# Convolution scores shifted on TensorE instead of transposed probabilities, with new instruction orders

## The chip, the cores and the metric

The kernel runs on one NeuronCore of a Trainium2 chip. The metric is the device time of one execution in microseconds (us); the kernel before took 2085.77 us, the median of 3 runs that lie between 2084.09 and 2086.56 us. In what follows TensorE is the matrix engine (PE in profiles, PEld for its weight loads), VectorE is DVE, ScalarE is ACT, GpSimd is POOL, and SyncE (SP) issues the DMAs.

## The reference

A batch of 32 graphs of 256 nodes with 384 features goes through two small graph networks, each of two layers, with a residual and a layer norm around each network. Cut to what matters here:

```python
# network 0, layers 0 and 1 (the kernel: l = 0, 1)
u = h_i . (W_left h_j) or h_i . (W_right h_j), by the side of the diagonal   # / sqrt(384)
p = exp(u) * adj;  attention = p / sum_j p
h = relu(layernorm(attention @ (h W_lin + b)))
# network 1, layers 0 and 1 (the kernel: l = 2, 3)
u = h_i . h_j / sqrt(384)
a = softmax_j(u) * adj;  attn = a / sum_j a
ctx = upper(attn) @ hl + diag(attn) * hs + lower(attn) @ hr     # hl, hs, hr: three linear maps of h
h = relu(layernorm(ctx) * g + beta)
```

In network 1 the matrix u is symmetric, because both of its factors are h; the probabilities are not, because each row i is shifted by its own maximum and divided by its own sum.

## The kernel before, in words

The 32 graphs are taken as 16 pairs; the two graphs of a pair are stream 0 and stream 1. Each stream goes through four layers, l = 0 and 1 (attention) and l = 2 and 3 (convolution). A matrix product in full precision is made of three products of float32r halves: each operand is split into `hi` (a cast, by ScalarE) and `lo` (operand minus hi, by VectorE), and TensorE does hi x hi, hi x lo and lo x hi.

What each engine does, and in which order, is written out by hand in `PROGRAMS` (line 38): one list of items `stage/layer/stream/part` for each engine, run once for each pair. A minus sign behind an item means that it belongs to the pair before, so the layers 2 and 3 of one pair run between the layers 0 and 1 of the next. Every engine runs its list strictly in order; a wait of one item holds up all behind it on that engine. Semaphores are counted by the ordinal of an item in a list (`GEMM_AT`, `TURN_AT` and so on, lines 147 to 159).

PSUM has eight banks. Four of them (`gemm_ps`) are used in rotation by the products of the list: the fifth product after one needs the bank that this one filled, and waits until VectorE or ScalarE has read it. Two banks are one buffer, `turn_ps`, with a single user at a time: whoever writes it waits for `turn_free`, which is raised when the last reader of the use before is done. Two are `ctx_ps`.

A stream of one pair in a convolution layer (l = 2, 3) goes like this:

- `score` (`score_convolution`, L456): 18 products of 256 columns into one bank of `gemm_ps`. The first products (hi x hi) need only the hi half of h; the rest wait for the whole split.
- `row_max` (DVE, L769): the row maxima, and one small operation that makes `-SCALE * max`.
- `score` on ACT (L642): two Exp activations of 256 columns with that bias, from the bank into `scores`; their sums are the softmax denominators. They free the bank.
- `mask_probs` (DVE, L779): the exps times the adjacency, as six 128x128 blocks in `work`: for each half of the rows the lower triangle and the upper triangle of its diagonal block, and its other block.
- `turn_probs` (PE, L467): six transposes of 128x128 into `turn_ps`.
- `turn_probs` on ACT (L651) and DVE (L951): the split of `turn_ps` into `probsT`, hi and lo.
- `context` (PE, L491): 18 products of 386 columns into `ctx_ps`.
- `value_left`, `value_self`, `value_right` (PE, L435): two products each, of 9 instructions of 384 columns. ACT writes the bias into the bank ahead of each (`seed`, L576); left and right are split into hi and lo (ACT L587, DVE L711), self is copied to `z` (ACT L636).
- `merge` (DVE, L907), a power on POOL (L1001), `norm` (ACT) and `turn` (PE L478, six transposes; ACT L606 in three chunks of relu and cast; DVE L724 in three chunks): the next layer's h.

In layers 0 and 1 the work is `project` (18 products of 256 columns), `value`, `score` (9 products of 384 columns for each half of the rows), `attend` (Exp on ACT; mask and split on DVE, L757), `context` (12 products), `norm` and `turn`; after layer 1 come the residual and an outer layer norm (`resid`, `stats`, `finish`).

An item of PE that reads the features of the next layer waits in `featured` (L406) for the whole split of `turn`. `context` waits until the values that it reads are split by DVE (`released`), and for the hi half of the probabilities at its start; the products with their lo half come last and wait in `split` (L504).

The adjacency and its transpose come from DRAM (`load_adj`, L314); `sym` is filled with the transpose and then, by one `copy_predicated` of 512 columns on DVE (L738), takes one triangle from the adjacency.

Of the kernel before, what the change touches and what calls it, by code (L numbers as in the profile page):

```python
# [7 lines left out]
I8 = mybir.dt.int8  # L8
# [20 lines left out]
TURN, TURN_PROBS, CONTEXT = "turn", "turn_probs", "context"  # L29
# [10 lines left out]
        context/2/0- value_self/2/1/1- value_self/2/1/0- value_left/2/1/0- value_right/2/1/0- turn/2/0-  # L40
        score/2/1- value_right/2/1/1- value_left/2/1/1- value_left/3/0/0- turn_probs/2/1- score/3/0-
        context/2/1- value_self/3/0/0- value_right/3/0/0- value_right/3/0/1- turn/2/1- value_left/3/0/1-
        value_self/3/0/1- score/3/1- turn_probs/3/0- value_self/3/1/1- context/3/0- value_left/3/1/1-
        value_right/3/1/1- project/0/0/1 value_left/3/1/0- turn_probs/3/1- project/0/0/2 value_right/3/1/0-
        project/0/0/0 value_self/3/1/0- score/0/0/0 value/0/0/0 context/3/1- value/0/0/1 score/0/0/1 value/0/1/1
        project/0/1/1 context/0/0 project/0/1/2 project/0/1/0 turn/0/0 value/0/1/0 score/0/1/0 score/0/1/1
        project/1/0/0 project/1/0/2 context/0/1 project/1/0/1 value/1/0/1 turn/0/1 score/1/0/0 score/1/0/1
        value/1/0/0 project/1/1/0 context/1/0 project/1/1/1 project/1/1/2 value/1/1/0 score/1/1/0 score/1/1/1
        turn/1/0 value/1/1/1 score/2/0 context/1/1 value_right/2/0/0 value_self/2/0/0 value_left/2/0/1
        value_right/2/0/1 turn_probs/2/0 value_left/2/0/0 value_self/2/0/1 turn/1/1  # L50
    """,
    "act": """
        seed_value_left/3/0/0- score/2/1- value_right/2/1/1- value_left/2/1/1- value_left/3/0/0-
        seed_value_right/3/0/0- turn_probs/2/1- seed_value_self/3/0/0- seed_value_right/3/0/1- score/3/0-
        seed_value_left/3/0/1- value_self/3/0/0- seed_value_self/3/0/1- norm/2/1- value_right/3/0/0- turn/2/1-
        value_right/3/0/1- seed_value_self/3/1/1- value_self/3/0/1- value_left/3/0/1- seed_value_left/3/1/1-
        turn_probs/3/0- seed_value_right/3/1/1- value_self/3/1/1- score/3/1- turn/in/0 value_left/3/1/1-
        seed_value_left/3/1/0- value_right/3/1/1- project/0/0/1 value_left/3/1/0- seed_value_right/3/1/0-
        project/0/0/2 turn_probs/3/1- value_right/3/1/0- seed_value_self/3/1/0- project/0/0/0 seed_value/0/0/0
        value_self/3/1/0- finish/3/0- turn/in/1 seed_value/0/0/1 seed_value/0/1/1 value/0/0/0 value/0/0/1  # L60
        attend/0/0 project/0/1/1 value/0/1/1 seed_value/0/1/0 norm/0/0 project/0/1/2 project/0/1/0 turn/0/0
        finish/3/1- value/0/1/0 attend/0/1 seed_value/1/0/1 project/1/0/0 project/1/0/2 norm/0/1 project/1/0/1
        value/1/0/1 seed_value/1/0/0 turn/0/1 value/1/0/0 attend/1/0 project/1/1/0 project/1/1/1
        seed_value/1/1/0 project/1/1/2 seed_value/1/1/1 value/1/1/0 finish/1/0 turn/1/0 attend/1/1 value/1/1/1
        seed_value_self/2/0/0 seed_value_right/2/0/0 score/2/0 value_right/2/0/0 seed_value_right/2/0/1
        seed_value_left/2/0/1 value_self/2/0/0 seed_value_left/2/0/0 value_left/2/0/1 seed_value_self/2/0/1
        turn_probs/2/0 value_right/2/0/1 value_left/2/0/0 finish/1/1 value_self/2/0/1 seed_value_self/2/1/1
        turn/1/1 seed_value_right/2/1/0 seed_value_left/2/1/0 seed_value_self/2/1/0 value_self/2/1/1 norm/2/0
        value_left/2/1/0 value_self/2/1/0 seed_value_right/2/1/1 value_right/2/1/0 seed_value_left/2/1/1
        turn/2/0  # L70
    """,
    "dve": """
        value_right/2/1/0- score/2/1- turn/2/0- mask/2/1- value_left/2/1/1- value_right/2/1/1- turn_probs/2/1-
        value_left/3/0/0- score/3/0- merge/2/1- mask/3/0- value_right/3/0/0- turn/2/1- value_right/3/0/1-
        value_left/3/0/1- score/3/1- turn_probs/3/0- mask/3/1- turn/in/0 value_left/3/1/1- merge/3/0-
        value_right/3/1/1- norm/3/0- value_left/3/1/0- project/0/0/1 resid/3/0- project/0/0/2 stats/3/0-
        value_right/3/1/0- turn_probs/3/1- project/0/0/0 score/0/0/0 value/0/0/0 turn/in/1 merge/3/1-
        score/0/0/1 value/0/0/1 attend/0/0 norm/3/1- context/0/0 value/0/1/1 norm/0/0 resid/3/1- stats/3/1-
        project/0/1/1 project/0/1/2 project/0/1/0 turn/0/0 score/0/1/0 value/0/1/0 score/0/1/1 attend/0/1
        project/1/0/0 context/0/1 project/1/0/2 norm/0/1 project/1/0/1 score/1/0/0 value/1/0/1 turn/0/1  # L80
        score/1/0/1 value/1/0/0 attend/1/0 project/1/1/0 context/1/0 norm/1/0 project/1/1/1 resid/1/0
# [975 lines left out]
```

## Time and profile before

| | before |
|---|---|
| median of 3 runs | 2085.77 us |
| the profiled execution | 2085.27 us, its span 2083.5 us |
| PE busy | 2041.2 us, 98% of the span |
| DVE busy | 1506.8 us, 72% |
| ACT busy | 1059.9 us, 51% |
| POOL busy | 207.3 us, 10% |
| TensorE's granted clock, mean | 0.997 |

Busy time is the time in which at least one instruction of the engine is under way. Matmuls overlap each other: one of 384 columns lasts 0.34 us in the records, yet the next starts after some 0.175 us. So what a matmul costs is read from the distance between the starts, not from its duration.

### The profile page before, as it was taken

What the parts mean: (1) busy time and instruction counts of PE and PEld (TensorE: products, weight loads), DVE (VectorE), ACT (ScalarE), POOL (GpSimd) and SP (SyncE); (2) the same over time, 40 slices, a digit from 0 to 9 for tenths busy, and PEclk for the clock granted to TensorE, in tenths of its full rate; (3) what the DMA queues carried; (4) which work ended last, traced back from release to release, by engine and by line L of the source; (5) the groups of instructions that cost most, each with busy time, mean ns of one, the idle gap of its engine ahead of it and who ended that gap; (6) DMA issues with size and microseconds to landing.
All of it is one profiled execution on the core that took longest, in us unless ns stands there. A gap on an engine that the chain in (4) does not pass through costs nothing.

```text
span 2083.5 us, 36228 instructions
## 1 busy us (share of the span) xinstructions
PE 2041.2 (98%) x13252; PEld 1999.2 (96%) x13252; DVE 1506.8 (72%) x4173; ACT 1059.9 (51%) x2309; POOL 207.3 (10%) x427
## 2 busy tenths in 40 slices
PE   7999999999999999999999999999999999999996
PEld 7999999999999999999999999999999999999996
DVE  6867677676777767777677776767767677676776
ACT  5564544546454454544545545455464544546454
POOL 0101001010010100101010110110101001010010
PEclk9999999999999999999999999999999999999999
DMA  6110010100101010010100101001010010101100
GB/s 205 54 50 20 24 46 16 54 16 31 39 16 54 16 46 24 17 54 24 39 24 16 54 24 47 16 22 56 16 52 18 24 47 16 54 16 31 39 1 16
DMA packets 62255, 74.70 MB, mean 36 GB/s; under 512 B 3840, under 2 KB 61824, under 8 KB 61952
## 3 DMA queue, kind: packets, MB, share of 16 engines
q1 hardware_dynamic: 62080, 72.37, 10.7%
q8 instruction: 109, 1.79, 0.3%
q14 instruction: 66, 0.54, 0.1%
HBM read 59.77 MB, written 12.58 MB: 35 GB/s over the span
## 4 chain that ended last, share of the span: by engine, by line
PE 90%; DVE 7%; issue 2%; ACT 1%; DMA 1%; DVEq 0%; POOL 0%; SPq 0%; ACTq 0%; POOLq 0%
PE gemm_ps L381 67%; PE ctx_ps L381 17%; PE turn_ps L488 4%; PE turn_ps L473 2%; DVE arena L868 1%; DVE small L806 1%; DVE arena L843 1%; DVE arena L857 1%; DVE scores L762 1%; DVE arena L791 1%; DVE val L711 0%; DMA x_mid<-w_dram 0%; ACT val L587 0%; DVE probsT L765 0%; DVE probsT L788 0%
## 5 line engine op out<-in xcount | busy, mean ns | idle before, releaser
L381 PE MATMUL gemm_ps<-w_hi,hT 128*128 128x384 f32 x3072 | 847.1, 341 | 4.8 <-ACT gemm_ps L582 4.8
L381 PEld LDWEIGHTS gemm_ps<-w_hi,hT 128*128 128x128 f32 x3072 | 562.9, 188 | 8.3 <-issue 8.3
L381 PE MATMUL gemm_ps<-w_lo,hT 128*128 128x384 f32 x1536 | 519.0, 338 | 0.0
L381 PE MATMUL gemm_ps<-hT,w_hi 128*128 128x256 f32 x2304 | 420.0, 283 | 7.2 <-DVE hT L720 7.2
L381 PEld LDWEIGHTS gemm_ps<-hT,w_hi 128*128 128x128 f32 x2304 | 362.5, 189 | 8.0 <-issue 7.9
L381 PE MATMUL gemm_ps<-hT,w_lo 128*128 128x256 f32 x1152 | 325.8, 283 | 0.0
L1001 POOL TENSOR_TENSOR small<-small,exps 128x2 f32<-128x2 f32 x192 | 142.6, 743 | 1705.8 <-DVE small L925 866.9
L582 ACT COPY gemm_ps<-bias_rows 128x384 f32<-128x384 f32 x512 | 243.6, 488 | 119.4 <-DVE val L711 73.6
L381 PEld LDWEIGHTS gemm_ps<-w_lo,hT 128*128 128x128 f32 x1536 | 288.8, 188 | 0.0
L381 PE MATMUL ctx_ps<-val,probsT 128*128 128x386 f32 x1344 | 282.6, 341 | 4.9 <-DVE probsT L765 4.7
L381 PEld LDWEIGHTS ctx_ps<-val,probsT 128*128 128x128 f32 x1344 | 234.3, 189 | 11.9 <-DVE probsT L765 8.3
L587 ACT CAST proj<-gemm_ps 128x512 fp32r<-128x512 f32 x192 | 112.7, 587 | 239.6 <-PE gemm_ps L381 238.7
L711 DVE TENSOR_TENSOR val<-gemm_ps,val 128x384 fp32r<-128x384 f32 x256 | 141.2, 552 | 122.8 <-ACT val L587 122.8
L381 PEld LDWEIGHTS gemm_ps<-hT,w_lo 128*128 128x128 f32 x1152 | 217.8, 189 | 0.0
L381 PE MATMUL gemm_ps<-proj,hT 128*128 128x384 f32 x1152 | 216.3, 339 | 0.7 <-ACT proj L587 0.7
L587 ACT CAST val<-gemm_ps 128x384 fp32r<-128x384 f32 x256 | 122.8, 480 | 179.8 <-PE gemm_ps L381 178.9
L381 PEld LDWEIGHTS gemm_ps<-proj,hT 128*128 128x128 f32 x1152 | 202.2, 189 | 0.9 <-ACT proj L587 0.9
L711 DVE TENSOR_TENSOR proj<-gemm_ps,proj 128x512 fp32r<-128x512 f32 x192 | 128.9, 684 | 39.3 <-ACT proj L587 37.5
L381 PE MATMUL gemm_ps<-hT 128*128 128x256 f32 x1152 | 154.2, 286 | 0.0
L381 PE MATMUL ctx_ps<-val_r,probsT 128*128 128x386 f32 x576 | 143.9, 340 | 4.5 <-DVE val_r L711 3.0
L381 PEld LDWEIGHTS gemm_ps<-hT 128*128 128x128 f32 x1152 | 144.7, 191 | 2.5 <-DVE hT L723 2.4
L806 DVE BATCH_NORM_STATS2 small<-arena 128x6 f32<-128x384 f32 x256 | 129.7, 548 | 2.5 <-issue 0.2
(91 smaller groups left out, 2369.4 us busy)
## 6 DMA issues: line engine op xcount, KB each, us to landing
x_in<-x_dram SPq DMA_DIRECT2D x32, 384.0 KB, 3.2
out_dram<-arena SPq DMA_DIRECT2D x32, 384.0 KB, 2.4
arena<-xT_dram SPq DMA_DIRECT2D x30, 384.0 KB, 3.2
adj<-adj_dram SPq DMA_DIRECT2D x32, 256.0 KB, 2.7
adjT<-adjT_dram SPq DMA_DIRECT2D x32, 256.0 KB, 3.0
sym<-adjT_dram SPq DMA_DIRECT2D x32, 256.0 KB, 3.7
x_mid<-w_dram SPq DMA_DIRECT2D x28, 192.0 KB, 2.4
arena<-w_dram SPq DMA_DIRECT2D x8, 192.0 KB, 5.0
```

The costliest lines, as they stand in the source:

```text
L381: ins = nc.tensor.matmul(out, st, mv, start=(fresh and done == 0), stop=(done == len(first + last) - 1), skip_group_check=not fresh)
L473: last = nc.tensor.transpose(turn_out(b), work[s][:, tile(b)], ident[:, :])
L488: last = nc.tensor.transpose(turn_ps[:, c * S + r * P:c * S + (r + 1) * P], src[:, r, tile(c)], ident[:, :])
L582: nc.scalar.copy(gemm_ps[k % GEMM_BANKS][:, 0:D], bias_rows[:, SEEDED[item[0]](item[1]), :])\
L587: nc.scalar.copy(dst, product_of(i, item)[:, 0:width]).then_inc(hi_done, 1)
L711: vec.tensor_tensor(lo, gemm_ps[k % GEMM_BANKS][:, 0:width], hi, ALU.subtract)\
L762: step(vec.tensor_tensor(blocks_flat(scores[s]), blocks_flat(scores[s]), blocks_flat(adjT[s]), ALU.mult))
L791: vec.tensor_tensor(p[:, r, 0:2, :], e_diag.unsqueeze(1).to_broadcast([P, 2, P]), tri, ALU.mult)
L806: step(vec.bn_stats(stats(s, r), src(r)))
L843: ins = vec.scalar_tensor_tensor(z[s][:, r, :], src(r), mean(s, r), ln_rows[:, l // 2, 0, :], ALU.subtract, ALU.mult)
L857: step(vec.scalar_tensor_tensor(z[s][:, r, :], z[s][:, r, :], col(s, RS + r, 1), ln_rows[:, l // 2, 1, :], ALU.mult, ALU.add))
L1001: gp.tensor_tensor(dst, src, exponent, ALU.pow).then_inc(pow_done, 1)
```

## The change

**Convolution scores.** `score_convolution` now writes `turn_ps`, not a bank of `gemm_ps`, and therefore waits for `turn_free` of the use before at its very start. `row_max` makes one small operation more (the negated maxima, float32r, in `maxima`), then `-SCALE * max`, and then a new operation of 256 columns: the identity times the negated maxima, twice side by side, into the hi half of `probsT`. ACT still does the two Exp activations with sums, but their output goes to `work` and is not used: only the sums are. A new PE item `shift` multiplies a matrix of ones with the two diagonal matrices and adds the result to the scores that stand in `turn_ps`, so that column i gets minus the maximum of row i. As u is symmetric, the shifted matrix is the transpose of the row-shifted one. A new ACT item `attend/2` and `attend/3` is one Exp of 512 columns from `turn_ps` into `scores`, and frees `turn_ps`. `mask_probs` multiplies with the transposed adjacency and its triangles. The six transposes are gone; the split into hi (`probs`, ACT) and lo (`probs`, DVE) reads `work` in SBUF.

**Products and whole splits.** Because `score` in layer 2 writes the buffer that `turn` of layer 1 has just filled, it can't start before the whole split of that buffer is read; before, its hi x hi products could.

**Smaller parts.** POOL's four triangle selections of a stream are now made out of `adjT` into `adj`, at an item `mask`, once DVE has read the diagonals. `sym` is filled from a third DRAM array that already holds the right triangle outside the diagonal blocks, so the 512-column `copy_predicated` becomes two of 128 columns. `merge` adds the row sums in two operations of one column instead of one of two. The load of the next pair's transposed x waits until DVE has read `work`, where it waited for the transposes.

**Orders.** All four lists of `PROGRAMS` are replaced. The multiset of values, projects, contexts and turns is the same.

```diff
             def score_convolution(i, item):
                 _, l, s, _ = item
-                out = bank(i, item)
+                if TURN_AT[i, item]:
+                    pe.wait_ge(turn_free, TURN_AT[i, item])
+                out = turn_ps[:, 0:BANK]
...
-            def turn_probs(i, item):
-                _, l, s, _ = item
-                pe.wait_ge(probs_ready, i * 4 + 2 * (l - 2) + s + 1)
-                if TURN_AT[i, item]:
-                    pe.wait_ge(turn_free, TURN_AT[i, item])
-                for b in range(6):
-                    last = nc.tensor.transpose(turn_out(b), work[s][:, tile(b)], ident[:, :])
...
+            def shift_scores(i, item):
+                _, l, s, _ = item
+                pe.wait_ge(shift_ready, i * 4 + nth(item) - 4 + 1)
+                pe.wait_ge(sums_done, i * 4 + nth(item) - 4 + 1)
+                for r in range(ROWS):
+                    last = nc.tensor.matmul(turn_ps[:, r * S:(r + 1) * S], ones[:, :], probsT[s][:, 0, 0:S],
+                                            start=False, stop=True, skip_group_check=True)
+                last.then_inc(shifted, 1)
...
+                elif stage == ATTEND and l >= 2:
+                    act.wait_ge(shifted, i * 4 + n - 4 + 1)
+                    nc.scalar.activation(scores[s][:, :, :].rearrange("p r j -> p (r j)"), turn_ps[:, 0:BANK],
+                                         ACT.Exp, scale=SCALE).then_inc(turn_free, 1)
...
             def row_max(i, item):
...
-                vec.tensor_scalar(col(s, NMAX), col(s, MAXV), -SCALE, None, ALU.mult).then_inc(max_ready, 1)
+                step(vec.tensor_scalar(maxima[:, s, :], col(s, MAXV), -1.0, None, ALU.mult))
+                settle()
+                vec.tensor_scalar(col(s, NMAX), maxima[:, s, :], SCALE, None, ALU.mult).then_inc(max_ready, 1)
+                at = probsT[s][:, 0, 0:S].rearrange("p (r j) -> p r j", r=ROWS)
+                vec.tensor_tensor(at, ident[:, :].unsqueeze(1).to_broadcast([P, ROWS, P]),
+                                  maxima[:, s, :].unsqueeze(2).to_broadcast([P, ROWS, P]), ALU.mult)\
+                   .then_inc(shift_ready, 1)
```

The new orders around the turn from one layer to the next, as far as the prediction speaks of them (a minus sign: of the pair before; the end of a list is followed by its start, one pair on):

```python
# PE
"... project/1/0/0 context/0/1 score/1/0/0 score/1/0/1 value/1/0/1 value/1/0/0 turn/0/1 context/1/0"
"project/1/1/2- project/1/1/1- project/1/1/0- value/1/1/0- score/1/1/0- turn/1/0- score/1/1/1- value/1/1/1-"
"score/2/0- context/1/1- value_self/2/0/1- value_self/2/0/0- value_left/2/0/1- shift/2/0- value_right/2/0/0-"
"value_left/2/0/0- turn/1/1- value_right/2/0/1- score/2/1- context/2/0- shift/2/1- ..."
"... context/3/0- score/3/1- value_self/3/1/0- value_right/3/1/0- value_left/3/1/1- shift/3/1-"
"value_self/3/1/1- value_right/3/1/1- project/0/0/2 project/0/0/0 project/0/0/1 value_left/3/1/0- ... context/3/1-"
# DVE
"... context/0/1- norm/0/1- score/1/0/0- score/1/0/1- attend/1/0- value/1/0/1- value/1/0/0- turn/0/1-"
"context/1/0- norm/1/0- ... score/1/1/0- turn/1/0- score/1/1/1- value/1/1/0- value/1/1/1- attend/1/1- score/2/0-"
"context/1/1- norm/1/1- resid/1/1- stats/1/1- finish/1/1- mask/2/0- turn/1/1- value_right/2/0/0- ..."
"... merge/3/0- value_left/3/1/1- mask/3/1- norm/3/0- value_right/3/1/1- probs/3/1- ... resid/3/0- value_left/3/1/0- ..."
# ACT
"... seed_value/1/0/1 norm/0/1 seed_value/1/0/0 attend/1/0 value/1/0/1 value/1/0/0 turn/0/1 ..."
```

At the same place the kernel before has, on PE: `context/0/1 project/1/0/1 value/1/0/1 turn/0/1 score/1/0/0 score/1/0/1 value/1/0/0 project/1/1/0 context/1/0`.

## Rows read from the trace of the kernel before

**Rows 1.** The page: busy us, share of the span and instructions of each engine.

```profile
PE 2041.2 (98%) x13252; PEld 1999.2 (96%) x13252; DVE 1506.8 (72%) x4173; ACT 1059.9 (51%) x2309; POOL 207.3 (10%) x427
```

**Rows 2.** Windows: stretch, length, busy us of each engine, PE clock, DMA share, GB/s.

```profile
960.00:1087.80 127.80, 127.15 (x830) 124.77 (x829) 93.16 (x259) 65.19 (x142) 12.78 (x26) 1.00 0.10 32
2040.00:2083.50 43.50, 27.87 (x166) 26.30 (x164) 26.86 (x81) 16.64 (x36) 4.77 (x8) 0.91 0.05 19
```

**Rows 3.** Waits of PE, whole span: total us, times, longest us.

```profile
PE turn_ps L473 <- DVE arena L793: 5.0, 16, 0.4
PE ctx_ps L381 <- DVE probsT L765: 4.7, 16, 1.6
PE ctx_ps L381 <- DVE val_r L711: 3.0, 16, 0.2
```

**Rows 4.** Groups of instructions by shape, PE: count, busy us, mean ns, idle before.

```profile
L473 PE MATMUL turn_ps<-ident,arena 128*128 128x128 f32 x384 | 53.2, 275 | 5.0 <-DVE arena L793 5.0
```

**Rows 5.** Timeline of PE: start us, us, engine, line, operation, count.

```profile
1003.47 2.40 PE L381 MATMUL gemm_ps<-hT 128*128 128x256 f32 x18
1005.70 0.34 PE L381 MATMUL gemm_ps<-w_hi,hT 128*128 128x384 f32 x1
...
1010.45 0.82 PE L473 MATMUL turn_ps<-ident,arena 128*128 128x128 f32 x6
1011.02 2.40 PE L381 MATMUL gemm_ps<-hT 128*128 128x256 f32 x18
```

**Rows 6.** Groups of instructions by shape, DVE and ACT.

```profile
L711 DVE TENSOR_TENSOR val<-gemm_ps,val 128x384 fp32r<-128x384 f32 x256 | 141.2, 552 | 122.8 <-ACT val L587 122.8
L755 DVE TENSOR_TENSOR scores<-gemm_ps,sym 128x256 f32<-128x256 f32 x128 | 54.3, 424 | 4.4
L738 DVE COPY_PREDICATED sym<-from_adj,adj 128x512 f32<-128x512 int8 x32 | 23.7, 740 | 0.0
L777 DVE TENSOR_SCALAR small<-small 128x2 f32<-128x2 f32 x64 | 10.8, 169 | 2.2
L641 ACT ACTIVATE scores<-scores 128x512 f32<-128x512 f32 x64 | 40.5, 633 | 65.3 <-DVE scores L755 65.2
L605 ACT CAST hT<-turn_ps 128x768 fp32r<-128x768 f32 x32 | 25.7, 804 | 10.4 <-PE turn_ps L488 10.4
L723 DVE TENSOR_TENSOR hT<-turn_ps,hT 128x768 fp32r<-128x768 f32 x32 | 30.6, 958 | 19.1 <-ACT hT L605 19.1
```

**Rows 7.** Timeline, DVE and PE, from the last score of layer 1, stream 0, to its context.

```profile
1087.69 0.29 DVE L753 COPY_PREDICATED gemm_ps<-take_side,gemm_ps 128x128 f32<-128x128 int8 x1
...
1090.81 0.69 DVE L767 TENSOR_TENSOR probsT<-scores,probsT 128x512 fp32r<-128x512 f32 x1
1090.83 0.48 PEld L381 LDWEIGHTS ctx_ps<-val,probsT 128*128 128x128 f32 x3 [0.35 <-DVE probsT L765]
```

**Rows 8.** Timeline, a turn in chunks: its transposes, and its last split on DVE.

```profile
1021.27 1.05 PE L488 MATMUL turn_ps<-ident,arena 128*128 128x128 f32 x6
...
1024.47 0.76 DVE L728 TENSOR_TENSOR hT<-arena,hT 128x256 fp32r<-128x256 f32 x2 [0.34 <-ACT hT L617]
```

**Rows 9.** Timeline after context/1/1: its last statistics, a mask, the activation that ends finish/1/1.

```profile
1109.42 0.56 DVE L806 BATCH_NORM_STATS2 small<-ctx_ps 128x6 f32<-128x384 f32 x1 [0.41 <-PE ctx_ps L381]
...
1114.55 0.28 DVE L788 SCALAR_TENSOR_TENSOR probsT<-scores,ident 128x128 fp32r<-128x128 f32 x1
...
1116.17 0.16 DVE L800 SCALAR_TENSOR_TENSOR small<-small 128x2 f32<-128x2 f32 x1
...
1119.20 0.71 ACT L591 ACTIVATE x_mid<-arena,small 128x384 f32<-128x384 f32 x1
```

**Rows 10.** Timeline, the end of the run: last transposes, last context, last activations.

```profile
2060.01 0.82 PE L473 MATMUL turn_ps<-ident,arena 128*128 128x128 f32 x6
...
2067.37 0.60 PE L381 MATMUL ctx_ps<-val_r,probsT 128*128 128x386 f32 x2 [1.49 <-issue]
...
2079.39 1.30 ACT L591 ACTIVATE arena<-arena,small 128x384 f32<-128x384 f32 x2 [10.31 <-POOL small L1004]
```

More of the change, by code:

```diff
@@ L61 @@
[L61 to L70, printed above, removed]
+        turn/2/0- probs/2/1- value_left/2/1/0- value_right/2/1/0- seed_value_left/3/0/0- value_self/2/1/0-
@@ new lines @@
+        project/1/1/2 seed_value/1/1/0 project/1/1/1 project/1/1/0 finish/1/0 seed_value/1/1/1 value/1/1/0
+        turn/1/0 attend/1/1 value/1/1/1 seed_value_self/2/0/1 seed_value_right/2/0/0 seed_value_left/2/0/1
+        seed_value_self/2/0/0 value_self/2/0/1 score/2/0 seed_value_left/2/0/0 attend/2/0 value_left/2/0/1
+        value_self/2/0/0 seed_value_right/2/0/1 value_right/2/0/0 finish/1/1 value_left/2/0/0 turn/1/1 probs/2/0
+        value_right/2/0/1 seed_value_right/2/1/1 seed_value_self/2/1/0 score/2/1 attend/2/1
@@ L71 @@
+        seed_value_left/2/1/1 value_right/2/1/1 seed_value_right/2/1/0 norm/2/0 value_left/2/1/1
+        seed_value_left/2/1/0 seed_value_self/2/1/1
     """,
     "dve": """
[L73 to L81, printed above, removed]
@@ L82 @@
-        project/1/1/2 stats/1/0 finish/1/0 value/1/1/0 score/1/1/0 score/1/1/1 turn/1/0 value/1/1/1 attend/1/1
-        score/2/0 context/1/1 norm/1/1 value_right/2/0/0 resid/1/1 mask/2/0 stats/1/1 value_left/2/0/1
-        turn_probs/2/0 finish/1/1 value_left/2/0/0 value_right/2/0/1 turn/1/1 merge/2/0 value_left/2/1/0
+        project/1/0/2- project/1/0/1- project/1/0/0- context/0/1- norm/0/1- score/1/0/0- score/1/0/1-
+        attend/1/0- value/1/0/1- value/1/0/0- turn/0/1- context/1/0- norm/1/0- resid/1/0- project/1/1/2-
@@ new lines @@
+        stats/1/0- project/1/1/1- project/1/1/0- finish/1/0- score/1/1/0- turn/1/0- score/1/1/1- value/1/1/0-
+        value/1/1/1- attend/1/1- score/2/0- context/1/1- norm/1/1- resid/1/1- stats/1/1- finish/1/1- mask/2/0-
+        turn/1/1- value_right/2/0/0- value_right/2/0/1- value_left/2/0/0- value_left/2/0/1- probs/2/0-
+        score/2/1- merge/2/0- mask/2/1- value_right/2/1/1- value_left/2/1/1- turn/2/0- value_left/2/1/0-
+        value_right/2/1/0- probs/2/1- score/3/0- merge/2/1- mask/3/0- value_left/3/0/0- value_right/3/0/1-
@@ new lines @@
+        probs/3/0- value_left/3/0/1- value_right/3/0/0- turn/2/1- score/3/1- turn/in/0 value_right/3/1/0-
+        merge/3/0- value_left/3/1/1- mask/3/1- norm/3/0- value_right/3/1/1- probs/3/1- project/0/0/2
+        project/0/0/0 project/0/0/1 resid/3/0- value_left/3/1/0- stats/3/0- score/0/0/0 turn/in/1 score/0/0/1
+        value/0/0/0 attend/0/0 value/0/0/1 merge/3/1- context/0/0 project/0/1/0 norm/0/0 norm/3/1- value/0/1/0
+        resid/3/1- project/0/1/2 stats/3/1- project/0/1/1 turn/0/0 value/0/1/1 score/0/1/0 score/0/1/1
```

163 lines of the change are left out of this document (86 added, 77 removed).

## The prediction

> **What bounds the kernel now.** I read the page first. PE is busy for 98% of the span, DVE for 72% and ACT for 51% [rows 1], so the time is what PE has to issue plus the gaps in it. The windows show one pair of graphs, 127.8 us long, at full clock: PE busy for 127.15, DVE for 93.2, ACT for 65.2 [rows 2]. DVE and ACT have room in sum. The waits of PE, third, show how little is left: 5.0, 4.7 and 3.0 us, each over 16 places, so 12.7 us in 16 pairs or 0.8 a pair [rows 3]. To each of these three waits belongs another 0.17 us or so that the records hide, because the matmul before it still counts as busy (0.34 us recorded, 0.175 from start to start); that makes about 1.3 us of real waiting a pair. The gain of any change is therefore bounded: PE's own work, read from distances between starts, and those 1.3 us.
>
> The distances [rows 5]: 18 products of 256 columns take 1003.47 to 1005.70, 2.23 us, 0.124 each. Three values of 9 products take 1005.70 to 1010.45, 4.75, so 1.58 each and 0.176 a product. The six transposes take 1010.45 to 1011.02, 0.57 us.
>
> **PE's work.** Removed: four groups of six transposes a pair, 4 x 0.57 = 2.3 us. Added: four shifts of two products of 256 columns, 4 x 2 x 0.124 = 1.0 us. Everything else on PE keeps its count. That is -1.3 us a pair and -21 us over 16 pairs. The group's row gives the mean transpose 275 ns [rows 4], which is a latency, not a price: 6 x 0.275 would be 1.65 us, three times the 0.57 that the next product has to wait. The Trainium skill, "TensorE: Matmul & The Clock Gate", Part 4, puts a transpose in a kernel's context at about 275 ns, and the trace's duration agrees with it; taken as a price it would say 105 us removed instead of 37, and the estimate would be near 2000 us. I go by the distance between starts.
>
> With the transposes goes their wait, 5.0 us in 16 places [rows 3] and the hidden part. The other two waits of rows 3 belong to places that the new order rearranges, so I take the whole 1.3 us off and count the new order's waits afresh.
>
> **DVE, ACT and the rest.** A convolution layer of a stream gets, on DVE, one small operation (0.169) and one of 256 columns (0.424, the nearest row), and one more small one in merge: 0.76 us, 3.0 a pair; the symmetric mask saves 2 x (0.74 - 2 x 0.29) = 0.3 [rows 6, 7]. So 93 goes to about 96 of 127.8. ACT gets four Exps of 512 columns, 2.5 us a pair [rows 6]. Both are hidden in sum; bounds: nothing, or 5.5 us a pair if all of it stood in PE's way. I take what the places below give. The mask's POOL work and DMA changes keep their sizes; the DMA share is 0.10 [rows 2], so a load started 2 us later is hidden, at the worst once a pair. I take 0.
>
> **The waits of the new order.** I followed the lists from handover to handover, with these durations, looking for the places where PE's cover is shorter than what it waits for.
>
> A. End of the list: score/1/0/1, value, value, turn/0/1, context/1/0, then project/1/1/2. Before the context, PE has two values and a turn behind the score: 2 x 1.58 + 0.57 = 3.7 us. DVE must by then have done the score, attend with both halves, and the two value splits that stand behind it. From the last score's first copy at 1087.69 to the start of the context at 1090.83 are 3.1 us, up to the hi half [rows 7]. In the new order DVE's copy can start 0.2 us after PE's score; some 2.8 to 3.1 us to hi; 0.7 for lo [rows 7]; two splits with gaps, 1.1 [rows 6]: 4.8. PE waits 1.1 us. The context takes 12 x 0.176 = 2.1. Then project/1/1/2 needs the whole split of turn/0/1: the fastest turn in chunks takes from its first transpose at 1021.27 to its last split at 1024.47 + 0.76 = 1025.23, 4.0 us [rows 8]. Turn and context cover only 2.7 of it, but the 1.1 us wait has covered the rest. So A costs 1.1 us in either way; without the first wait the second would be 1.3. Before, two scores and a value stood behind turn/0/1, 4.7 us.
>
> B. context/1/1: after score/1/1/1 PE has a value and score/2/0, 1.58 + 2.16 = 3.7 us. Here turn/1/0's split (0.96 on DVE [rows 6]), score and both value splits stand ahead of attend: hi is ready at about 4.2. 0.5 us.
>
> C. turn/1/1: cover from context/1/1's end is three values, the shift, two values: 8.1 us. The chain runs from 1109.42 to 1119.20 + 0.71 = 1119.91 [rows 9], 10.5 us, with a mask (1114.55 to 1116.33, 1.8) and a value split of 0.5 [rows 6] in between that the new DVE list no longer has there, so 8.2; its start is 0.3 later, behind row_max. 8.5, so 0.4 us.
>
> D. score/2/1 must now find turn_ps free, so it waits for turn/1/1's whole split. The hi cast (0.80) and the lo (0.96, behind mask/2/0) stand against one value of 1.58 [rows 5, 6]. 0.6 us. This is where "whole splits" costs; at score/2/0 a score and a value cover it.
>
> The other handovers come out covered, some by 0.3 us or less (context/3/0, the shift of 2/1, the bank for project/0/0/0). A to D are 2.6 us in full. PE's own small restarts inside their covers (some 0.1 us each after a change of item) are absorbed by a wait, so I take 2.1.
>
> **Ends of the run.** The last pair has no next pair to fill in. Before, PE goes from the last transposes at 2060.01 to the last context at 2067.37, with 1.49 us of waiting there, and 12 us of DVE, POOL and ACT work end it [rows 10]. Between the two PE has 0.57 and two values, 3.7 us of work, so 3.6 us of waits. In the new order the last context waits for the split of value_left/3/1/0, and DVE has merge/3/0, a split, the mask, norm/3/0, another split, probs/3/1 and resid/3/0 ahead of it. Counted from the end of context/3/0, DVE is done with the split in front of these at 6.6 us and with them and value_left/3/1/0 at some 17.3 (splits 0.55, probs 0.96, mask 1.8, and about 6.5 for the three others); PE has 2.2 + 6 x 1.58 + 0.25 = 11.9 of work, so 5.4 us of waits. That is +2 us, once. The first 40 us wait for weights in both orders: 0, with 3 us either way.
>
> **Sum.** A pair: -2.3 + 1.0 - 1.3 + 2.1 = -0.5 us. Times 16: -8; ends: +2. The profiled execution took 2085.27 and becomes 2079. It lies 0.5 below the median shown, which I leave out. A measurement here can tell about 0.2%, 4 us, from no change.
>
> **The rivals.**
> 1. The whole saving arrives. PE's real waits stay at 1.3 a pair, because my chains are some tenths too long at each place. For it: the order of before has only 0.8 us of waits on record [rows 3], and DVE has 30 us of room [rows 2]. Against: A is two waits deep, and one of them rests on rows 8 alone. -21 and 0 to +2 at the end: 2065. Chance 0.26.
> 2. It cancels. A to D cost their full 2.6, nothing absorbed: -2.3 + 1.0 - 1.3 + 2.6 = 0.0 a pair, and +2 at the end: 2087. Chance 0.20.
> 3. Slower. The single turn_ps decides. In the list around score/2/0 it is held from the score over a context of 2.1, three values and the shift to the last Exp: 2.2 + 2.1 + 4.75 + 0.25 + 0.6 = 9.9 us [rows 5, 6]. A transposed block held it for 0.57 + 0.80 + 0.96 and gaps, 2.5. Where a score or a turn comes up late, all behind it on PE slips, and DVE hands the delay on to the next row_max. It decides from 1.3 us a pair of waits beyond those of before; with 0.4 us at two of the thin covers beside the 2.6 it is +0.8 a pair, +13, and +2 at the end: 2100. Against: PE's first use of turn_ps behind the shift is two values later. Chance 0.17.
> 4. Transposes cost what they last [rows 4]. Then 4 x 1.65 = 6.6 goes and 1.0 comes, 5.6 a pair, near 2000. The starts in rows 5 speak against it: the next product begins 0.57 us after the first transpose. Chance 0.01.
>
> My forecast has 0.36. No change reaches down to 2081 on the profiled execution's scale, so some 0.23 of it is faster and 0.13 within. With rivals 1 and 4 that is 0.50 faster. Of rival 2, 0.09 is within and 0.11 above; with rival 3 that is 0.22 within and 0.28 slower. The range reaches down to 2060, past rival 1, and up to rival 3 at 2100. The forecast's own range is 2071 to 2086.
>
> **What would show it.** Right: the PE group of six transposes from work gone, and two products of 256 columns into turn_ps at 0.12 apart; a pair of about 127.3 us; PE waits at the context of layer 1, stream 0, for a value split of DVE (about 1 us, 16 times), at score/2/1 for a split of turn_ps, and at turn/1/1 for the finish. DVE near 1550 us, ACT near 1100. Wrong for rival 1: none of these waits above 0.2. For rival 3: shifts or scores that wait for ACT's Exp, and DVE full in front of them. What would make it wrong at all: a shift product that costs more than 0.124, or a first pair that waits longer for its weights.

## The result and the profile after

The kernel after takes 2057.22 us, the median of four runs (2056.04 to 2059.21); the kernel before took 2085.91 beside it (2084.09 to 2086.56). The ratio is 0.9863, with a 95% interval of 0.985 to 0.9877. The time is 22 us under the forecast of 2079, and 3 us below the range of 2060 to 2100. The prediction was wrong. Faster was its likeliest outcome, and that came; the size did not. The step that failed most is what it took as the gaps of the order before: it counted PE's recorded waits and held all shorter gaps for equal in both kernels.

The page of the kernel after, busy time of each engine, answers to [rows 1]; its windows over one pair in the middle, to [rows 2].

```profile
PE 2004.7 (97%) x12996; PEld 1976.4 (96%) x12996; DVE 1537.7 (75%) x4398; ACT 1090.4 (53%) x2373; POOL 201.6 (10%) x425
```

```profile
960.00:1085.80 125.80, 124.67 (x815) 123.24 (x814) 95.00 (x273) 67.05 (x146) 12.50 (x26) 1.00 0.10 32
```

A pair takes 125.8 us instead of 127.8. PE's busy time falls by 36.5 us, DVE's rises by 31, ACT's by 30: both a little less than costed (1550 and 1100 were forecast). So the loss of room on DVE and ACT is not what decides.

PE's waits over the whole span, total, count and longest, answer to [rows 3].

```profile
PE ctx_ps L391 <- DVE val L725: 13.8, 17, 1.3
PE gemm_ps L391 <- DVE hT L734: 7.4, 1, 7.4
PE gemm_ps L391 <- ACT gemm_ps L592: 5.1, 2, 3.6
PE turn_ps L391 <- DVE hT L737: 4.8, 16, 0.3
```

The first and the fourth are places A and D of the prediction, 16 pairs each (the seventeenth wait of the first row is in the first pair). The timeline at A, stream 0 of layer 1 (start, length, engine, line, operation, count):

```profile
1069.10 0.30 DVE L770 COPY_PREDICATED gemm_ps<-take_side,gemm_ps 128x128 f32<-128x128 int8 x1 [0.20 <-PE gemm_ps L391]
...
1071.80 0.69 DVE L784 TENSOR_TENSOR probsT<-scores,probsT 128x512 fp32r<-128x512 f32 x1
1071.96 0.82 PE L498 MATMUL turn_ps<-ident,arena 128*128 128x128 f32 x6
1072.15 0.48 ACT L597 CAST val<-gemm_ps 128x384 fp32r<-128x384 f32 x1 [1.10 <-PE gemm_ps L391]
1072.41 1.02 DVE L725 TENSOR_TENSOR val<-gemm_ps,val 128x384 fp32r<-128x384 f32 x2
...
1073.53 2.34 PE L391 MATMUL ctx_ps<-val,probsT 128*128 128x386 f32 x12 [0.76 <-DVE val L725]
```

The context could start at 1071.96 + 0.57 = 1072.53 and starts at 1073.53, when DVE has made the lo half and then two value splits. Averaged over eleven pairs this place costs 0.93 us, counted as in the table below. At D, the score of layer 2, stream 1:

```profile
1101.32 0.48 DVE L853 TENSOR_SCALAR x_mid<-arena,small 128x384 f32<-128x384 f32 x1 [0.80 <-POOL small L1018]
1101.59 0.71 ACT L601 ACTIVATE x_mid<-arena,small 128x384 f32<-128x384 f32 x1 [0.29 <-POOL small L1021]
...
1101.99 0.91 PE L498 MATMUL turn_ps<-ident,x_mid 128*128 128x128 f32 x6
...
1102.66 0.42 PE L391 MATMUL gemm_ps<-w_hi,hT 128*128 128x384 f32 x1
...
1102.91 0.33 PE L391 MATMUL gemm_ps<-w_lo,hT 128*128 128x384 f32 x1
1102.94 0.80 ACT L615 CAST hT<-turn_ps 128x768 fp32r<-128x768 f32 x1 [0.26 <-PE turn_ps L498]
...
1103.77 0.96 DVE L737 TENSOR_TENSOR hT<-turn_ps,hT 128x768 fp32r<-128x768 f32 x1 [0.27 <-ACT hT L615]
...
1104.14 0.34 PE L391 MATMUL gemm_ps<-w_hi,hT 128*128 128x384 f32 x1
...
1104.78 2.42 PE L391 MATMUL turn_ps<-hT 128*128 128x256 f32 x18 [0.31 <-DVE hT L737]
```

The score starts 0.64 us after the last product of the value where 0.175 would do: 0.46 lost to the split of `turn_ps` that ends at 1104.73. These rows show one thing more. The first product behind six 128-column instructions starts at 1102.66, the next at 1102.91: 0.25 apart, not 0.175. A group of transposes leaves a gap of 0.08 behind it.

The shift, and the product that follows it:

```profile
1098.60 0.40 PE L485 MATMUL turn_ps<-probsT,ones 128*128 128x256 f32 x2
1098.83 0.34 PE L391 MATMUL gemm_ps<-w_hi,hT 128*128 128x384 f32 x1
1099.01 0.33 PE L391 MATMUL gemm_ps<-w_lo,hT 128*128 128x384 f32 x1
```

0.23 us for two products, and no such gap behind.

**Where the time came from.** I took the distances between PE's starts in both traces, eleven pairs in the middle, and subtracted what an undisturbed start takes (0.175 or 0.176 for 384 columns, 0.120 for 256, and 0.096 for 128, which is the 0.57 of a group by six). "Waits" are the gaps above 0.15 us, "small gaps" the rest. Some gaps lie close to that line, so the two rows are sure to some 0.06; their sum, 3.40 before and 2.70 after, does not depend on it.

| us a pair | before | after | difference | predicted |
|---|---|---|---|---|
| transposes of probabilities, shifts | 2.30 | 0.96 | -1.34 | -1.3 |
| waits | 1.48 | 1.63 | +0.15 | +0.8 |
| small gaps | 1.92 | 1.07 | -0.85 | 0 |
| whole pair | 127.85 | 125.79 | -2.05 | -0.5 |

Sixteen pairs give -32.8. The last matmul of the run starts 26.3 us earlier (2070.4, now 2044.1), so the ends of the run, its first pairs and its last ones, cost 6.5, where +2 was forecast.

### The profile page after: what moved, and what is told of

It is laid out like the page before. It is cut to its first block, busy times and chain, and to the rows that moved or that the text cites. A ratio compares the mean times of both kernels' runs of the same rounds, so it can differ in the third digit from the quotient of the medians.

```text
span 2057.2 us, 36003 instructions
## 1 busy us (share of the span) xinstructions
PE 2004.7 (97%) x12996; PEld 1976.4 (96%) x12996; DVE 1537.7 (75%) x4398; ACT 1090.4 (53%) x2373; POOL 201.6 (10%) x425
## 4 chain that ended last, share of the span: by engine, by line
PE 87%; DVE 7%; ACT 3%; issue 1%; DMA 1%; SPq 0%; ACTq 0%; DVEq 0%; POOL 0%; POOLq 0%
PE gemm_ps L391 62%; PE ctx_ps L391 17%; PE turn_ps L391 5%; PE turn_ps L498 3%; DVE hT L737 1%; ACT hT L615 1%; DVE val L725 1%; DVE scores L779 1%; ACT scores L655 1%; PE turn_ps L485 1%; DVE probsT L782 1%; DVE scores L772 1%; DVE probsT L784 1%; DMA x_mid<-w_dram 1%; DVE gemm_ps L770 0%
## 5 line engine op out<-in xcount | busy, mean ns | idle before, releaser
L1018 POOL TENSOR_TENSOR small<-small,exps 128x2 f32<-128x2 f32 x192 | 137.0, 716 | 1842.9 <-DVE small L946 735.3
L391 PEld LDWEIGHTS turn_ps<-hT 128*128 128x128 f32 x1152 | 144.6, 190 | 9.9 <-DVE hT L737 9.9
L391 PE MATMUL turn_ps<-hT 128*128 128x256 f32 x1152 | 149.4, 284 | 4.8 <-DVE hT L737 4.8
L646 ACT COPY arena<-gemm_ps 128x384 f32<-128x384 f32 x128 | 60.4, 484 | 163.3 <-PE gemm_ps L391 163.3
```

The costliest lines, as they stand in the source:

```text
L391: ins = nc.tensor.matmul(out, st, mv, start=(fresh and done == 0), stop=(done == len(first + last) - 1), skip_group_check=not fresh)
L646: nc.scalar.copy(z[s][:, g, :], bank[:, 0:D]).then_inc(gemm_free[GEMM_AT[i, item] % GEMM_BANKS], 1)
L1018: gp.tensor_tensor(dst, src, exponent, ALU.pow).then_inc(pow_done, 1)
```

## The experiments

Each is compared with the kernel before, timed beside it (2085.58, 2087.01 and 2086.20 us for runs 1 to 4, 5 to 8 and 9 to 12).

**1. What a shift costs.** The kernel after with each shift done twice, with halves.

```diff
-                for r in range(ROWS):
+                for r in (*range(ROWS), *range(ROWS)):
...
-            vec.memset(ones[:, :].bitcast(F32), 1.0)
+            vec.memset(ones[:, :].bitcast(F32), 0.5)
```

> The kernel after, but each shift is made of four products of 256 columns instead of two, with 0.5 in place of the ones. It prices the shift. Theory 1 (a product costs its distance between starts, 0.12 us, and nothing around it): 64 x 2 x 0.12 = 15 us more than after, 2072. Theory 2 (the shift costs more, a wait or a restart around each): the added two products would show the same 0.12 apart, and 20 us or more only if the later Exp pushes other work. A rival: the shift lies in slack before the Exp and costs nothing: 2057.

2068.84 us, ratio 0.9927 (0.991 to 0.9943). That is 11.6 above the kernel after; a pair takes 126.59, 0.80 more. The four extra pairs of products are worth 0.96 by their starts (0.12 each). Against that, the gaps in `turn/1/1` and `turn/2/0`, 0.18 and 0.19 a pair in the kernel after, are 0.11 shorter each: the longer shift covers part of them. The price of the shift stands.

**2. What a group of transposes costs.** The kernel before with each group done twice.

```diff
-                for b in range(6):
+                for b in (*range(6), *range(6)):
```

> The kernel before, with each of the 64 groups of six transposes done twice, the second writing the same blocks. It prices six transposes in the middle of PE's stream. By distance between starts (0.109 us each in the records): 64 x 6 x 0.109 = 42 us more, 2128. By the prediction's 0.57 for a group: 36 us, 2122. If a transpose cost its recorded duration of 0.275: 105 us, 2191.

2119.41 us, ratio 1.016 (1.0145 to 1.0175): +33.8, a pair 129.96, +2.1. The timeline of the kernel with doubled transposes, one group and the product behind:

```profile
1043.95 1.47 PE L473 MATMUL turn_ps<-ident,arena 128*128 128x128 f32 x12
1045.17 0.42 PE L381 MATMUL gemm_ps<-w_hi,hT 128*128 128x384 f32 x1
1045.43 0.33 PE L381 MATMUL gemm_ps<-w_lo,hT 128*128 128x384 f32 x1
```

Twelve take 1.22 us where six take 0.57, so the second six add 0.65, six times the 0.109 between the starts inside a group. Four times 0.65 is 2.6 a pair; 0.41 of it vanishes at `context/2/0`, whose gap falls from 0.44 to 0.03. So the 42 us of the first price is nearer than the 36 of the prediction's: 33.8 were measured and 16 x 0.41 = 6.6 were swallowed by a wait, 40 together. It rules out 0.275 us each, which would have been +105. The Trainium skill, "TensorE: Matmul & The Clock Gate", Part 4, gives about 275 ns for a transpose in a kernel; the records here have that as its duration [rows 4], and the doubled groups show that it isn't what PE loses. And the last two rows have the gap behind again, 0.26 for 0.175, once for a group of six or twelve. The two parts, 0.57 up to the next start and 0.085 in the second one, make the same within 0.01: the gap is the rest of the price of the transposes, which the next start alone doesn't show.

**3. The transposes left out.** The kernel before in its own orders; the probabilities are split as they lie in `work`, untransposed.

```diff
-                    nc.scalar.copy(probsT[s][:, 0, :], turn_ps[:, 0:6 * P]).then_inc(turn_hi, 1)
+                    nc.scalar.copy(probsT[s][:, 0, :], work[s]).then_inc(probs_hi, 1)
```

> The kernel before in its old orders, with the 64 groups of transposes left out: the split reads the untransposed probabilities from work in SBUF, so the context multiplies with the wrong side; no shift is added. Theory 1 (a group costs 0.57 of its own, 0.085 restart of the product behind it and 0.12 to 0.14 of waiting in front: 0.80): 51 us less than before, 2035. Theory 2 (the prediction: 0.57 and a wait of 0.46 a pair): 37 + 7 = 44 us less, 2042. If other waits of the old order take the place: 2050 or more.

2058.46 us, ratio 0.9871 (0.9856 to 0.9885): -27, about half of what I expected, though it is without the shift. A pair falls by 1.63 only. The group of the turn from layer 1 to 2 in this kernel (busy, mean ns, idle before and what ended it):

```profile
L482 PE MATMUL turn_ps<-ident,x_mid 128*128 128x128 f32 x192 | 29.1, 283 | 16.8 <-DVE x_mid L823 16.7
```

16.7 us of waits for `x_mid` in 17 places, where the kernel before has 0.5. With the group at layer 2, stream 0 and its 0.46 us wait gone, PE arrives at `turn/1/1` before the residual is ready; measured between starts that is 1.19 us a pair. Of the 3.1 us a pair that the removal frees (four times 0.66, and the wait of 0.46), 1.63 arrive; this one wait takes 1.2.

**4. The new computation in the old orders.** Each `turn_probs` becomes a shift as early as the buffer allows; all else keeps its place.

```diff
-turn/2/0- score/2/1- value_right/2/1/1- value_left/2/1/1- value_left/3/0/0- turn_probs/2/1- score/3/0-
+turn/2/0- score/2/1- value_right/2/1/1- value_left/2/1/1- shift/2/1- value_left/3/0/0- score/3/0-
```

> The new computation in the old orders: shift stands on PE one to three products behind its score, attend behind it on ACT, turn_probs is probs; bias seeds and one row_max moved only as far as the banks and turn_ps force it. Theory 1 (the gain is PE's own work and the orders only had to make room): -51 + 15 = -36 us against before at best, and near after, 2055 to 2065, if the old orders cover turn_ps being held. Theory 2 (the orders carry a large part): 2075 or slower, with PE waiting for turn_ps at score/2/1 and score/3/0, behind turns that need 4 us.

2201.04 us, ratio 1.0547 (1.0532 to 1.0563), a pair 134.99. Its waits of PE:

```profile
PE turn_ps L351 <- DVE hT L702: 49.5, 16, 3.1
PE gemm_ps L351 <- DVE hT L694: 28.6, 16, 6.9
PE ctx_ps L351 <- ACT probsT L626: 15.8, 16, 1.1
PE turn_ps L458 <- DVE x_mid L813: 15.0, 17, 1.2
```

The first is `score/2/1`, now right behind `turn/2/0`: its first instruction waits for all of that turn's split, 3.3 us a pair, because score and turn share one buffer. This is the cost of "whole splits", and rival 3's mechanism: one `turn_ps`, and a score behind a turn. It is 52 of the 115 us that this kernel loses against the one before. The other rows are three more waits, before `project/0/0/1` (1.6 us a pair between starts), `context/2/1` (1.1) and `turn/1/1` (1.1). And the granted clock falls: in all four runs its mean is 0.982 to 0.986 where the kernel before has 0.997, and in the profile it is at half once in each pair, behind the 3.09 us that PE stands still before `score/2/1`. The window of one such stretch:

```profile
1060.60:1064.00 3.40, 3.40 (x14) 3.40 (x14) 1.35 (x4) 0.82 (x4) 0.00 (x0) 0.50 0.00 0
```

Summed over the starts in these stretches that is some 25 us, an estimate from the distances. The kernel after has neither this wait nor a fallen clock between its first and its last pair. This is one way to place the shifts in the old orders, and another might lose less. The fourth corner, the old computation in the new orders, wasn't tried.

**5. The old stretch around turn/0/1.** The kernel after with `context/0/1 ... turn/0/1 score/1/0/0 score/1/0/1 value/1/0/0 project/1/1/2 context/1/0`, to take away place A.

```diff
-project/1/0/0 context/0/1 score/1/0/0 score/1/0/1 value/1/0/1 value/1/0/0 turn/0/1 context/1/0
+context/0/1 project/1/0/0 value/1/0/1 turn/0/1 score/1/0/0 score/1/0/1 value/1/0/0 project/1/1/2 context/1/0
```

> The kernel after, with the stretch around turn/0/1 in the manner of the old order on PE, ACT and DVE: value/1/0/1 and turn/0/1 stand before the two scores of layer 1, and project/1/1/2 before context/1/0. Theory (wait A is the order's, and its cover comes from the scores): the 0.93 us a pair before context/1/0 falls to the 0.3 to 0.4 that before had there, 8 to 10 us less than after, 2048. Rival (the chain behind it sets the pair: finish/1/0 and turn/1/0 come later by as much, or another wait grows): 2055 to 2062.

2076.25 us, ratio 0.9951 (0.9936 to 0.9966): 19 slower than the kernel after. That is outside both expectations. A falls from 0.93 to 0.31, but the first score of layer 1, stream 1 now waits inside for the split of its projection, 1.48 us a pair:

```profile
PE gemm_ps L351 <- DVE proj L685: 21.3, 16, 1.7
```

**6. The first bank freed early.** `score/2/1` waits for the first of the two banks only.

```diff
-                    vec.tensor_tensor(lo, turn_ps[:, 0:KC * S], hi, ALU.subtract).then_inc(turn_free, 1)
+                    vec.tensor_tensor(lo[:, 0:BANK], turn_ps[:, 0:BANK], hi[:, 0:BANK], ALU.subtract).then_inc(low_free, 1)
+                    vec.tensor_tensor(lo[:, BANK:KC * S], turn_ps[:, BANK:KC * S], hi[:, BANK:KC * S], ALU.subtract)\
+                       .then_inc(turn_free, 1)
```

> The kernel after, with DVE's lo split of turn/1/0 and turn/1/1 in two instructions, 512 and 256 columns; a score waits only for the first, which is the bank that it writes. Theory (D, 0.46 us before score/2/1, is the wait for the whole split): 0.3 of it goes, and DVE pays 0.06 twice a pair: 4 to 5 us less than after, 2052 to 2053. Rival (context/2/0 then waits for its value splits instead): 2057.

2058.84 us, ratio 0.9867 (0.9852 to 0.9882): no difference. D falls from 0.46 to 0.205, and 0.253 us of new waiting stand in front of `context/2/0`, behind it, for a value split. The wait was real and the gain went to the next handover.

**7. DVE reordered at the end.** Last pair only: DVE makes the splits of `value_right/3/1/1` and `value_left/3/1/0` before the mask, the norm and the residual.

```diff
+                if item == stage_of("value_left/3/1/0"):
+                    out += [(i, item), (i, stage_of("norm/3/0")), (i, stage_of("resid/3/0"))]
+                    continue
```

> The kernel after, where for the last pair alone DVE does the split of value_right/3/1/1 ahead of mask/3/1, and norm/3/0 and resid/3/0 behind the split of value_left/3/1/0. Theory (the end costs 4.6 us more than before's because the last products wait for splits that stand behind stream 0's norm, and because the granted clock then falls to half under the last context): 3 to 5 us less than after, 2052 to 2054, and the last context at full clock. Rival (the end is set by the chain of stream 1 whatever DVE does first): 2057.

2059.43 us, ratio 0.9868 (0.9851 to 0.9884): no difference. PE still pauses, for 4.0 us, and the last context still takes 5.4. The cause of the pause was not on DVE alone. In the kernel after, the last value waits for its bias, which ACT writes behind the cast of the last probabilities:

```profile
2033.13 0.83 ACT L666 CAST probsT<-arena 128x768 fp32r<-128x768 f32 x1 [1.68 <-DVE arena L815]
...
2033.86 0.48 ACT L592 COPY gemm_ps<-bias_rows 128x384 f32<-128x384 f32 x1
...
2034.48 0.66 PE L391 MATMUL gemm_ps<-w_hi,hT 128*128 128x384 f32 x1 [3.55 <-ACT gemm_ps L592]
2034.94 0.52 PE L391 MATMUL gemm_ps<-w_lo,hT 128*128 128x384 f32 x1
...
2038.91 0.98 PE L391 MATMUL ctx_ps<-val_r,probsT 128*128 128x386 f32 x2 [1.21 <-issue]
```

**8. Runs 5 to 7 at once**, the three edits together.

> The three edits together. If they act at different places, the gains add: 8 to 10, 4 to 5 and 3 to 5, 2038 to 2043. If one chain through DVE carries them all, hardly more than the best alone.

2077.80 us, ratio 0.9959 (0.9944 to 0.9974): as run 5 alone, because its wait of 1.5 us a pair is there again.

**9. The end, with ACT's part.** As run 7, and on ACT the bias of the last value goes ahead of `probs/3/1`.

```diff
+                if item == stage_of("probs/3/1"):
+                    out += [(i, stage_of("seed_value_left/3/1/0")), (i, item)]
+                    continue
```

> The kernel after, with the last pair alone in another order: on ACT the bias of the last value goes ahead of the cast of the last probabilities, on DVE the splits of the last two values go ahead of the mask, the norm and the residual of stream 0. Theory (the end costs some 4 us more than before because the last context waits behind these items and then runs at a lower granted clock): TensorE no longer idles for 3.5 us, the clock stays at full, the last context takes 3.2 us instead of 5.2, and the run ends 3 to 5 us earlier, near 2053. Rival (the path at the end goes through the norm and residual of stream 0 and the last statistics, whatever TensorE does): the clock stays up, but the time is within 1 us of the kernel after, 2056 to 2058. A repeat of the previous attempt, which moved DVE's items only, would again show the idle stretch.

2055.08 us, ratio 0.985 (0.9834 to 0.9867). The windows of this kernel over its last value and context, and the start of that context:

```profile
2027.40:2041.10 13.70, 10.47 (x59) 9.81 (x57) 11.41 (x33) 5.08 (x12) 1.00 (x1) 1.00 0.00 0
```

```profile
2033.91 0.41 PE L406 MATMUL gemm_ps<-w_hi,hT 128*128 128x384 f32 x1 [1.05 <-ACT gemm_ps L607]
...
2037.93 0.59 PE L406 MATMUL ctx_ps<-val_r,probsT 128*128 128x386 f32 x2 [2.19 <-issue]
```

The first pause is 1.05 us instead of 3.55, the second 2.19 instead of 1.21, the clock stays at full, and the context takes 3.1 us from its first start to its last instead of 5.2. From the first `project` of the fifteenth pair to the start of the last matmul it is 259.7 us instead of 264.8. But most of these 5.1 us is the clock, and that is not the new order's doing alone: run 11, whose last pair has the orders of the kernel after and the same pause of 3.55, also has its last context at full clock, in 3.1 us; so has run 1. What the order itself gives is the shorter pauses, 1.5 us together. The medians differ by 2.1 only, and their intervals overlap, so a gain of this run is not shown. In the profiled execution the first three pairs, where the kernels are the same, took 2.1 us longer than in the kernel after, so starts of runs vary by as much.

**10. D and the wait behind it.** Run 6, and DVE makes the split of `value_left/2/0/1` before `finish/1/1`.

```diff
-stats/1/1- finish/1/1- mask/2/0- turn/1/1- value_right/2/0/0- value_right/2/0/1- value_left/2/0/0- value_left/2/0/1-
+stats/1/1- value_left/2/0/1- finish/1/1- mask/2/0- turn/1/1- value_right/2/0/0- value_right/2/0/1- value_left/2/0/0-
```

> The kernel after, with two changes in each pair: score/2/1 waits for the first bank of turn_ps alone (the split of the turn is made in two pieces), and DVE makes the split of value_left/2/0/1 before finish/1/1. Theory: the wait of 0.46 us at score/2/1 is real, and the last try gained nothing because the same time came back in front of context/2/0, behind a value split that stood late; with the split early both are gone, 0.25 us a pair, 4 us in all, near 2053. Rival (finish/1/1 is on the chain to turn/1/1, which had no spare cover): the moved split makes turn/1/1 late by up to 0.5 us a pair, and the time is 2057 to 2065.

2053.57 us, ratio 0.9845 (0.983 to 0.9859), a pair 125.54, 0.25 less, as the theory had it. `turn/1/1` did not get late. The medians differ by 3.7 and the intervals still overlap; what shows the gain is the pair, since the new wait of run 6 in front of `context/2/0` is gone and D stays at 0.20.

**11. The lo half late.** The kernel after with the lo half of layer 1, stream 0 behind the two value splits.

```diff
-attend/1/0- value/1/0/1- value/1/0/0- turn/0/1-
+attend/1/0- value/1/0/1- value/1/0/0- attend_lo/1/0- turn/0/1-
```

> The kernel after, with DVE's lo half of the probabilities of layer 1, stream 0 made behind the two value splits instead of in front of them. Theory: context/1/0 waits there for a value split that stands 0.7 us behind the lo half, and only its last products need the lo half; the wait of 0.93 us falls by about 0.6, of which some comes back at project/1/1/2, which needs the whole split of turn/0/1: -0.25 to -0.3 us a pair, near 2052.5. Rival (the second wait takes over in full, as the prediction had it: one wait covers the other): the time stays within 1 us of the kernel after.

2057.48 us, ratio 0.9864 (0.985 to 0.9879): no difference, the rival was right. The wait in front of `context/1/0` falls from 0.93 to 0.73, and 0.23 appear in front of `project/1/1/2`, which needs the whole split of `turn/0/1`: 0.96 together. Place A is two waits deep, and one covers the other.

**12. Runs 9, 10 and 11 at once**, the three edits together.

> The kernel after with the three changes of the runs beside it at once: the last pair's order, the first bank of turn_ps freed early with the early split of value_left/2/0/1, and the late lo half of layer 1, stream 0. Theory (the gains lie at different places and add up): the sum of the three, near 2045. Rival (TensorE's list is slack elsewhere, so that one gain only uncovers the next handover): no better than the best of the three by more than 1 us.

2051.01 us (2050.78 to 2051.08), ratio 0.9831 (0.9817 to 0.9846). This beats both kernels; its interval lies wholly below that of the kernel after. A pair takes 125.53, 0.26 less than in the kernel after, which makes 4 of the 6.2 us that the medians differ by. The end, counted from the same start as in run 9, takes 260.6 us. The sum of the single gains would be 5.5 (2.1, 3.7 and -0.3), and 6.2 came; 2045 was too much hope, since it counted on a gain from run 11.

## Why the prediction was wrong

By its own steps:

- **The bound and PE's work: right up to the next start.** -1.3 us a pair from 2.3 of transposes out and 1.0 of shifts in; the traces show -1.34, and run 1 shows the price of the shift. Run 2 shows that six transposes cost 0.65 and not 0.57; the missing part is in the next point. Rival 4 is out (its sum left the new waits of 2.1 out; with them it is near 2010, not 2000, and run 2 excludes either).
- **The sum left out the small gaps of before: the step that failed most.** It took "PE's real waits" of 1.3 us a pair off, read from the three waits of [rows 3], and supposed everything below them equal in both kernels, without a reason. But the kernel before had 1.92 us a pair in gaps of up to 0.15 and the kernel after has 1.07. Four times 0.085, so 0.34, are the restarts behind the four groups: the price of a group is 0.57 and 0.085 behind it, 0.66. That was to be seen before, in the start behind any group; the prediction measured up to the next start and stopped there. The rest are real waits of the old order, most of them too short for the list of waits. Start by start, and with the gaps above 0.15 counted too, the two traces have a pair's gaps before and inside `turn/2/1` at 0.40 us before and 0.07 after, `turn/1/0` 0.38 and 0.06, `score/2/0` (which used to start on half a split) 0.20 and nothing, `value_left/2/0/1` 0.12 and 0.01; 0.13 come in new at `turn/2/0` and 0.11 at `project/1/1/2`. So the new order gives these handovers more cover, which the prediction, looking only for covers that shrink, never counted. Small gaps are 0.85 x 16 = 14 us of the error. Waits and small gaps together fell by 0.70 us a pair, where the forecast had them rise by 0.8.
- **The new waits: mechanism right, sizes too large.** A 0.93 (forecast 1.1), B 0.24 (0.5), C about 0.1, below the line of a wait (0.4), D 0.46 (0.6): 1.63, where 2.1 was taken. A and D stand where the prediction put them and for the reasons it gave; run 11 shows that A is two deep. (The 0.6 of D doesn't follow from the terms given for it: 0.80 + 0.96 - 1.58 is 0.18. The rest is the 0.28 us in which the cast has not yet started, and the steps between the operations.) C is the misreading: the chain to `x_mid` did take the 8.5 us that were worked out, but six transposes read two halves of `x_mid`. In the rows at D, DVE has the first half ready at 1101.32 + 0.48 = 1101.80 and ACT the second at 1101.59 + 0.71 = 1102.30, and the turn starts at 1101.99: only its last three transposes need the activation. In all, 0.47 x 16 = 7.5 us of the error.
- **The old waits: 1.48, not 1.3.** 3 us.
- **DVE and ACT: right.** 1537.7 and 1090.4.
- **The ends: +6.5, not +2.** The place at the end was found and its waits rightly sized: between starts, PE's last pauses are 5.3 us where they were 3.4, +1.9. The term put at nothing is the clock: the prediction had PE go on at full speed behind the pause. At half clock the last context took 2.1 us longer and the last value 1.2, and the profiled execution of the kernel before had none of that. This part differs from execution to execution: in runs 1 and 11, with the same orders at the end, the last context ran at full clock. The remaining 1.3 or so are in the first pairs: between 30 and 45 us PE is busy for 12.13 us where it was busy for 15.00. I did not test that part, and it varies as well: the first three pairs of run 9, in the same order, took 2.1 us longer than those of the kernel after.

Put together: 2079 - 14 - 7.5 - 3 + 4.5 = 2059, which is the profiled execution of the kernel after (2059.21).

**The rivals.** Rival 1 was nearest, 2065: PE's waits did stay about where they were (1.48 and 1.63). But that is a coincidence of two sums, since its sign, no wait above 0.2, did not come; the waits changed places. Rival 2 needed the full 2.6 of new waits, and 1.63 came. Rival 3 is a real mechanism, shown in run 4 at 3.3 us a pair before `score/2/1`, which the new orders keep out: in them only D is left of it. What spoke most for a small gain, that removing cover uncovers the next wait, is real too (runs 3, 5, 6, 11), and was charged for places where it did not come.

## What to carry to other kernels

On an engine that is 98% busy, the recorded waits are not all that can be won: sum the distances between starts over a period, subtract what undisturbed starts take, and put the small gaps into the account with the waits. Price an instruction group from its first start to the second start behind it, or double it in a run. And where a change shortens the cover of a later handover, expect part of the gain to be lost there: of the mended waits in the middle of the run, the gain came whole only where the next one was mended with it (run 10). Differences of up to some 3 us in the total can here come from the clock at the end of the run alone (2.1 + 1.2 us in the kernel after), so a gain of a few tenths a pair is read from the period of a pair.

## What the runs showed of the hardware

Six transposes of 128x128 cost the next products 0.66 us: 0.57 up to the next start, and 0.085 in the second one. That is six times the 0.109 between their starts, and in run 2 six more add the same. Two shifts of 256 columns leave no such gap.

TensorE's clock at the end of the run: in the kernel after, PE pauses from 2030.9 to 2034.5 and resumes at half clock (0.50 granted, the level of 1.2 GHz), with 0.32 us between starts of 384 columns instead of 0.175. Windows of that stretch, with the granted clock as the third number from the end:

```profile
2025.00:2030.90 5.90, 5.90 (x35) 5.61 (x33) 3.99 (x13) 3.47 (x10) 0.68 (x1) 1.00 0.00 0
2030.90:2034.50 3.60, 0.05 (x2) 0.05 (x1) 3.45 (x13) 1.69 (x3) 0.32 (x1) 0.84 0.00 0
2034.50:2038.00 3.50, 3.21 (x9) 2.70 (x9) 2.39 (x5) 0.26 (x1) 0.00 (x0) 0.50 0.00 0
2042.00:2044.10 2.10, 2.10 (x9) 2.10 (x8) 0.68 (x2) 0.78 (x2) 0.00 (x0) 0.63 0.19 73
```

In run 9 the pauses are 1.05 and 2.19 us and the clock stays at 1.00 throughout. In run 12 the pauses are the same two, and the last context nevertheless begins at a lower clock:

```profile
2027.30:2031.30 4.00, 1.82 (x9) 1.53 (x9) 3.33 (x13) 1.21 (x2) 0.00 (x0) 1.00 0.01 2
2031.30:2034.50 3.20, 3.16 (x12) 3.19 (x13) 3.02 (x7) 0.00 (x0) 0.00 (x0) 0.63 0.00 0
```

So the order of run 9 does not make sure of the full clock. Nor is it needed: run 11 has the last orders of the kernel after. Its pause and its last context, and the window of that context:

```profile
2034.03 0.66 PE L351 MATMUL gemm_ps<-w_hi,hT 128*128 128x384 f32 x1 [3.55 <-ACT gemm_ps L552]
...
2038.35 0.59 PE L351 MATMUL ctx_ps<-val_r,probsT 128*128 128x386 f32 x2 [1.21 <-issue]
```

```profile
2038.30:2041.40 3.10, 3.05 (x17) 3.08 (x18) 2.04 (x8) 0.48 (x1) 0.89 (x2) 1.00 0.00 0
```

In run 1, behind a recorded pause of 3.31 us, PE runs its last value and its last context at full clock:

```profile
2046.80:2053.00 6.20, 4.99 (x27) 4.60 (x27) 5.01 (x14) 1.09 (x3) 0.89 (x2) 1.00 0.01 3
```

So the same pause, within 0.3 us and in the same order, was followed by a long stretch at half clock, a short one or none. What decided between the executions stays open.
